# A looped block pipeline of the Delta rule and the last stage of a mixture of experts: fewer turns of the loop, and a stage written out

## What was changed

In the Delta rule the loops of GpSimd, ScalarE, VectorE and TensorE make four turns of eight blocks in place of sixteen turns of two (TensorE's is shown, the others change in the same way; the alternation of buffers stays). In the experts' last stage the loops are written out. Each block has its own semaphore for its four gathers, TensorE transposes straight from the gathered rows, and `z` and `centre` have two buffers each. TensorE's and VectorE's programs interleave block n + 1 with block n, and the output's semaphore is raised by the multiply itself.

```diff
-        scattered, gathered = ctx.semaphore("c_scattered", start=0), [ctx.semaphore(f"c_gathered{b}", start=0) for b in range(NB)]
+        scattered, gathered = ctx.semaphore("c_scattered", start=0), [ctx.semaphore(f"c_gathered{j}", start=0) for j in range(NB * NBLK)]
 ...
-            norm.allocate(scope)
-            back, tile = s3("back", [P, NT, D]), s3("back_tile", [P, 4, D])
-            z, y = s3("z", [P, KD, BLK]), s3("y", [P, KD, BLK])
+            square, std, rstd, eps = s3("norm_square", [P, KD, BLK]), s3("norm_std", [P, BLK]), s3("norm_rstd", [P, BLK]), s3("norm_eps", [P, 1])
+            back, y = s3("back", [P, NT, D]), s3("y", [P, KD, BLK])
+            z2, centre2 = ([s3(f"{w}{j}", [P, KD, BLK]) for j in range(2)] for w in ("z", "centre"))
+            BLOCKS, TILES = NB * NBLK, BLK // P
+            turn_ps, mean_ps, var_ps = bank[0:2], bank[2], bank[3]
             with nc.Block() as block:
                 @block.gpsimd
                 def _(pool):
-                    nc.gpsimd.memset(norm.eps[:], 1e-5).then_inc(eps_ready, 1)
+                    nc.gpsimd.memset(eps[:], 1e-5).then_inc(eps_ready, 1)
                     for t in range(NT):
                         nc.gpsimd.indirect_dma_start(back[:, t], None, io["sorted_out"][:, :],
-                                                     bass.IndirectOffsetOnAxis(ap=place[:, t:t + 1], axis=0)).then_inc(gathered[t // TB], 16)
+                                                     bass.IndirectOffsetOnAxis(ap=place[:, t:t + 1], axis=0)).then_inc(gathered[t // TILES], 16)
 
                 @block.sync
                 def _(sp):
-                    with sp.Fori(0, NB * NBLK) as n:
-                        sp.wait_ge(written, n + 1 + START)
-                        sp.dma_start(io["x2"][:, :, bass.ds(RES + n * BLK, BLK)], y[:]).then_inc(stored, 16)
+                    for n in range(BLOCKS):
+                        sp.wait_ge(y_done, n + 1 + START)
+                        sp.dma_start(io["x2"][:, :, RES + n * BLK:RES + n * BLK + BLK], y[:]).then_inc(stored, 16)
                     for edge in (0, RES + NB * T):
                         sp.dma_start(io["x2"][:, :, edge:edge + 2 * CH], y[:, :, 0:2 * CH]).then_inc(stored, 16)
-                    sp.wait_ge(stored, 16 * (NB * NBLK + 2) + START)
+                    sp.wait_ge(stored, 16 * (BLOCKS + 2) + START)
 
                 @block.tensor
                 def _(pe):
-                    with pe.Fori(0, NB * NBLK) as n:
-                        pe.wait_ge(y_copied, n + 1 + START)
+                    def turned_back(n):
+                        pe.wait_ge(gathered[n], 16 * TILES)
                         pe.wait_ge(z_ready, n + START)
                         for m in range(KD):
-                            for t in range(4):
-                                mm = nc.tensor.transpose(bank[m][:, P * t:P * t + P], tile[:, t, P * m:P * m + P], ident[:])
+                            for t in range(TILES):
+                                mm = nc.tensor.transpose(turn_ps[m][:, P * t:P * t + P], back[:, TILES * n + t, P * m:P * m + P], ident[:])
                         mm.then_inc(y_turned, 1)
-                        norm.tensor(pe, n, z, z_ready, n + 1, bank[2][:], bank[3][:])
+
+                    def mean(n):
+                        pe.wait_ge(z_ready, n + 1 + START)
+                        pe.wait_ge(centred, n + START)
+                        for k in range(KD):
+                            mm = nc.tensor.matmul(mean_ps[:], ones[:], z2[n % 2][:, k], start=(k == 0), stop=(k == KD - 1))
+                        mm.then_inc(mean_ready, 1)
+
+                    def variance(n):
+                        pe.wait_ge(squared, n + 1 + START)
+                        for k in range(KD):
+                            mm = nc.tensor.matmul(var_ps[:], ones[:], square[:, k], start=(k == 0), stop=(k == KD - 1))
+                        mm.then_inc(var_ready, 1)
+
+                    turned_back(0)
+                    mean(0)
+                    for n in range(BLOCKS):
+                        if n + 1 < BLOCKS:
+                            turned_back(n + 1)
+                        variance(n)
+                        if n + 1 < BLOCKS:
+                            mean(n + 1)
 
                 @block.scalar
                 def _(act):
                     act.wait_ge(eps_ready, 1 + START)
-                    for b in range(NB):
-                        act.wait_ge(gathered[b], 16 * TB)
-                        with act.Fori(0, NBLK) as i:
-                            n = i + NBLK * b
-                            act.wait_ge(y_turned, n + START)
-                            nc.scalar.copy(tile[:], back[:, bass.ds(4 * i + TB * b, 4)]).then_inc(y_copied, 1)
-                            norm.scalar(act, n, bank[3][:])
+                    for n in range(BLOCKS):
+                        act.wait_ge(centred, n + 1 + START)
+                        nc.scalar.activation(square[:], centre2[n % 2][:], ACT.Square).then_inc(squared, 1)
+                        act.wait_ge(var_ready, n + 1 + START)
+                        act.wait_ge(rstd_ready, n + START)
+                        nc.scalar.activation(std[:], var_ps[:], ACT.Sqrt, bias=eps[:]).then_inc(std_ready, 1)
 
                 @block.vector
                 def _(dve):
-                    with dve.Fori(0, NB) as b, dve.Fori(0, NBLK) as i:
-                        n = i + NBLK * b
-                        xb = batch_major(x)[:, :, bass.ds(PAD + b * (PAD + T) + i * BLK, BLK)]
+                    def residual(n):
+                        first = PAD + (n // NBLK) * (PAD + T) + (n % NBLK) * BLK
+                        xb = batch_major(x)[:, :, first:first + BLK]
                         dve.wait_ge(y_turned, n + 1 + START)
+                        dve.wait_ge(centred, max(n - 1, 0) + START)
                         for m in range(KD):
-                            last = nc.vector.tensor_tensor(z[:, m], bank[m][:], xb[:, m], ALU.add)
+                            last = nc.vector.tensor_tensor(z2[n % 2][:, m], turn_ps[m][:], xb[:, m], ALU.add)
                         last.then_inc(z_ready, 1)
+
+                    def centre(n):
+                        dve.wait_ge(mean_ready, n + 1 + START)
                         dve.wait_ge(z_ready, n + 1 + START)
+                        dve.wait_ge(y_done, max(n - 1, 0) + START)
+                        nc.vector.tensor_tensor(centre2[n % 2][:], z2[n % 2][:], mean_ps[:].unsqueeze(1).broadcast_to([P, KD, BLK]),
+                                                ALU.subtract).then_inc(centred, 1)
+
+                    residual(0)
+                    centre(0)
+                    for n in range(BLOCKS):
+                        if n + 1 < BLOCKS:
+                            residual(n + 1)
+                        dve.wait_ge(std_ready, n + 1 + START)
+                        dve.wait_ge(y_done, n + START)
+                        nc.vector.reciprocal(rstd[:], std[:]).then_inc(rstd_ready, 1)
+                        if n + 1 < BLOCKS:
+                            centre(n + 1)
+                        dve.wait_ge(rstd_ready, n + 1 + START)
                         dve.wait_ge(stored, 16 * n + START)
-                        norm.vector(dve, n, z, y[:], bank[2][:])
-                        dve.wait_ge(norm.done, n + 1 + START)
-                        dve.sem_inc(written, 1)
+                        nc.vector.tensor_tensor(y[:], centre2[n % 2][:], rstd[:].unsqueeze(1).broadcast_to([P, KD, BLK]), ALU.mult).then_inc(y_done, 1)
 ...
+    TURNS = 8
 ...
-                with pe.Fori(0, NBLOCKS // 2) as i:
-                    for p in range(2):
-                        n = 2 * i + p
+                with pe.Fori(0, NBLOCKS // TURNS) as i:
+                    for turn_of in range(TURNS):
+                        n, p = TURNS * i + turn_of, turn_of % 2
                         m = n + 1
                         u = n * CB
                         was, now = pe.snap(u + START), pe.snap(u + 1 + START)
```

More of the change, by code:

```diff
@@ L86, with __init__ @@
 class Norm:
-    def __init__(self, nc, ctx, name, ones, centred=True, buffers=True):
+    def __init__(self, nc, ctx, name, ones, centred=True):
         self.nc, self.name, self.ones, self.centred = nc, name, ones, centred
@@ L98, in __init__, with sb @@
         self.std_ready, self.done = sem("std_ready"), sem("done")
[L99 to L104, removed]
+        def sb(part, shape):
+            return ctx.enter_context(nc.sbuf_tensor(f"{name}_{part}", shape, F32))
         self.square, self.centre = sb("square", [P, KD, BLK]), sb("centre", [P, KD, BLK])
@@ L545, in experts @@
         r_hid_turned, r_hid_copied, r_down, r_out = (sem(n) for n in ("r_hid_turned", "r_hid_copied", "r_down", "r_out"))
-        y_copied, y_turned, z_ready, written, stored, eps_ready = (sem(n) for n in ("y_copied", "y_turned", "z_ready", "written", "stored", "eps_ready"))
```

(21 more changed lines are left out.)

## What the kernel has to compute

```python
# end of the experts: every token's row comes back from the order by expert
y = shared_out + routed_out
x = layernorm(x + y)
# the Delta rule, 16 heads of 64 x 64, along the tokens
def step(s, inp):
    qt, kt, vt, at, bt = inp
    s = s * at[..., None]
    u = einsum('bhd,bhdv->bhv', kt, s)
    s = s + bt[..., None, None] * (kt[..., None] * (vt - u)[..., None, :])
    out = einsum('bhdv,bhd->bhv', s, qt)
    return (s, out)
```

## Where the time went without the edit

| what | value |
|---|---|
| time, median of 3 runs | 4956.14 us (4954.43 to 4956.41) |
| the profiled execution | 4974.13 us, its span 4972.3 us |
| busy: TensorE, VectorE, ScalarE, GpSimd | 82%, 46%, 39%, 29% of the span |
| experts' last stage, first transpose to last output | 1776.03 to 1914.34 us |
| TensorE busy, 1800 to 1900 us (that stage) | 50.58 of 100 us, granted clock 0.59 |
| TensorE busy, 2000 to 2100 us (Delta rule) | 91.60 of 100 us, granted clock 1.00 |

### Profiler output for the unedited kernel

How to read it: one execution, slowest core, us unless ns; L and a number is a source line. 1 busy time by engine, 2 the same in 40 slices (tenths; PEclk the granted TensorE clock), 3 DMA queues, 4 the chain that set the end, 5 groups by cost and what they waited for, 6 DMA issues and landing times. The chain is left out here.

```text
span 4972.3 us, 149167 instructions
## 1 busy us (share of the span) xinstructions
PE 4087.4 (82%) x66016; PEld 2717.0 (55%) x66017; DVE 2290.4 (46%) x3437; ACT 1944.8 (39%) x2842; POOL 1426.8 (29%) x1335
## 2 busy tenths in 40 slices
PE   8887698776898843988888889888888888688865
PEld 4333243323445512877777777777777777333322
DVE  4333353332311133656655666566656665333344
ACT  2223123321111122555565556555655565211122
POOL 0000000000300021655565556555555565000000
PEclk9888899887799955999999999999999999898988
DMA  2000000002301112000000000000000000100000
GB/s 113 3 0 0 2 15 0 0 0 80 116 10 38 35 53 76 8 10 10 9 8 10 10 9 8 10 10 10 7 10 10 10 8 9 55 17 17 13 15 25
DMA packets 76385, 105.41 MB, mean 21 GB/s; under 512 B 7424, under 2 KB 58432, under 8 KB 73536
## 3 DMA queue, kind: packets, MB, share of 16 engines
q1 hardware_dynamic: 65600, 74.07, 4.4%
q10 hardware_dynamic: 7168, 14.17, 0.8%
q0 software_dynamic: 3072, 8.39, 0.5%
HBM read 68.69 MB, written 27.92 MB: 19 GB/s over the span
## 5 line engine op out<-in xcount | busy, mean ns | idle before, releaser
L589 POOL MEMSET c_zeros<- 128x256 f32 x1 | 0.3, 312 | 1210.2 <-POOLq L51 1210.2
L1441 DVE TENSOR_TENSOR d_rhs_lv<-d_qk,d_ex 128x256 f32<-128x256 f32 x386 | 242.6, 681 | 0.0
L2031 PE MATMUL f_bank<-f_y,f_w 128*128 128x512 f32 x512 | 228.4, 607 | 6.7 <-DVE f_y L2067 6.4
L1096 POOL TENSOR_TENSOR d_lhs_diag<-d_kb,d_ex 128x512 f32<-128x512 f32 x65 | 147.4, 2267 | 103.3 <-ACT d_exs L1233 98.6
L2031 PEld LDWEIGHTS f_bank<-f_y,f_w 128*128 128x128 f32 x512 | 100.5, 197 | 138.3 <-issue 127.9
L410 PE MATMUL l_bank<-y,w 128*128 128x512 f32 x256 | 130.8, 676 | 51.7 <-DVE y L452 51.7
L1714 PE MATMUL d_Y<-d_rhs_diag,d_lhs_diag 64*64 64x128 f32 x2048 | 83.7, 308 | 99.0 <-issue 53.9
L132 ACT ACTIVATE l_norm_square<-l_norm_centre 128x1024 f32<-128x1024 f32 x24 | 25.4, 1057 | 356.5 <-DVE l_norm_centre L145 356.5
L1470 DVE COPY_PREDICATED d_UQ<-d_level_masks,d_Z 128x256 f32<-128x256 uint32 x256 | 99.0, 438 | 140.2 <-issue 67.7
L1130 POOL TENSOR_TENSOR d_kqG<-d_qk,d_exs 128x1024 f32<-128x1024 f32 x64 | 152.5, 2383 | 0.0
L1668 PE MATMUL d_f<-d_rows,d_pick 64*128 64x128 f32 x1584 | 117.8, 289 | 39.8 <-DVE d_qk L1416 19.2
(11 more groups left out here) (360 smaller groups left out, 10856.0 us busy)
## 6 DMA issues: line engine op xcount, KB each, us to landing
sorted_in<-c_zeros SPq DMA_DIRECT2D x1, 5248.0 KB, 27.1
c_r_in<-sorted_in SPq DMA_DIRECT2D x40, 128.0 KB, 2.0
sorted_out<-c_r_y ACTq DMA_DIRECT2D x40, 128.0 KB, 1.7
c_gate<-in_expert_gate SPq DMA_DIRECT2D x9, 512.0 KB, 13.7
c_up<-in_expert_up SPq DMA_DIRECT2D x9, 512.0 KB, 14.4
c_down<-in_expert_down SPq DMA_DIRECT2D x9, 512.0 KB, 14.9
f_mid<-mid SPq DMA_DIRECT2D x9, 512.0 KB, 4.0
d_xb<-x SPq DMA_DIRECT2D x34, 128.0 KB, 2.5
```

The costliest lines, as they stand in the source:

```text
L1096: nc.gpsimd.tensor_tensor(lhs_diag[:], kb2[p][:, c], ex[:, 4], ALU.mult)
L1441: last = nc.vector.tensor_tensor(rhs_lv[:, l, :, j].rearrange("p h (m t) -> p h m t", t=half), blocks(qk2[p][:, c, :, j], half)[:, :, :, 1 ...
L2031: mm = nc.tensor.matmul(dst[m % 2][:], w[:, k, P * m:P * m + P], y2[:, k], start=(k == 0), stop=(k == KD - 1))
```

## On the chip

Run time went down by 2.5%.

| | median | lowest to highest |
|---|---|---|
| before | 4956.27 us | 4954.43 to 4958.24 |
| after | 4834.80 us | 4829.93 to 4838.16 |

The ratio is 0.9754, 95% interval 0.9737 to 0.9771: 121.5 us less. The profiled execution of before (4974.13 us) was slower than the timed ones and that of after (4834.11 us) was not, so the two spans differ by 140.0 us.

The account below looks back on a forecast made before the run. TensorE was taken to bound the Delta rule, and no engine the experts' last stage, a chain of eight blocks. Savings of 60 + 61 = 121 us off 4956 gave 4836 us, 8 in 10 between 4800 and 4880 us.

Parts of the forecast that it names:

- 60 us for the Delta rule: Delta rule loops: taking away 12 of 16 turns at some 5 us each saves 60 us.
- 61 us for the experts' last stage: Experts' last stage: earlier start and interleaved blocks end its tail at 1851 us against 1914.3 us, 61 us less.
- 4.3 us a turn of idle time: Delta rule, TensorE: idle time put down to issue, 38.3 us over nine turns from 2050 to 3300 us.
- the 0.77 us wait that stays: Delta rule, TensorE: wait at the same point inside the body, taken off each turn's gain.
- 1.5 us for the fallen clock: Delta rule, TensorE: added per turn because the first 32 products after a jump take 1.98 us instead of 1.10 us.
- some 5 us a jump: Delta rule, TensorE: saving per loop turn taken away, from idle issue time, less the wait that stays, plus the fallen clock.
- The range of 42 to 83 us for this term: Delta rule: bounds on the 60 us saving, from 3.5 to 6.9 us a turn.
- its upper bound, 6.9 us a turn: Delta rule: highest saving allowed per turn taken away, giving 83 us for the term.
- The way to a slower kernel: Delta rule: code fetching makes each jumpless block pay 5 us, 80 us more against 61 us less, 4975 us; slower 0.03.
- The start after four gathers: Experts' last stage: TensorE waits for four gathers, not sixteen, so first transposes can start 15 us earlier.
- the loop that remains: Experts' last stage: centring, square, variance 3.8, root, reciprocal and handovers, about 10.5 us a block; mean, residual, output hide beside it.
- a table load: Experts' last stage: one table load counted in the 61 us saving.

## Review

### Why the prediction was right

Forecast were 4836 us, 8 in 10 between 4800 and 4880 us; measured were 4834.8 us. That close a hit is partly luck: of the two terms, 60 us for the Delta rule and 61 us for the experts' last stage, one was too high in the medians and the other too low. The main causes of the 121.5 us are two, and each was run alone. The larger is the experts' last stage, above all the interleaving of its blocks: with only this stage changed the kernel took 4891.6 us, 69.1 us less. The other is TensorE's twelve jumps back fewer in the Delta rule: with only its loops changed the kernel took 4911.2 us, 49.5 us less.

- **TensorE's jump back costs the path, and its number counts.** The forecast took 4.3 us a turn of idle time in which TensorE waits for nothing that the profile shows (put down to issue; 3.5 us of it are the standing at the loop's end), less the 0.77 us wait that stays, plus 1.5 us for the fallen clock, for some 5 us a jump. The mechanism holds: with the changed loop on TensorE alone, and sixteen turns left on the other three engines, the kernel took 4911.6 us, as with all four loops changed (4911.2 us). With eight turns of four blocks 16.9 us of the gain were gone, 4.2 us for each jump more, and the Delta rule was 23.6 us longer in the trace, 5.9 us for each.
- **The size of a jump was read from a dear execution.** In the two profiled executions twelve jumps make 61.2 us (2220.9 against 2159.7 us for the Delta rule), and the forecast's 60 us is right for them. But the profiled execution of before took 4974.1 us, 18 us over the median of its timed ones. Its clock stayed low longer after each jump: worked out from the granted clock in the 12 us behind each, about 6.5 us at 1.2 GHz, against 4.7 and 5.3 us in two other kernels with sixteen turns, whose Delta rules took 2206.1 and 2217.1 us. That is not all of it, since the standings were longer in those two, 3.9 and 4.2 us on average against 3.6 us. In medians a jump is worth 4.1 us (3.4 to 5.0 us by the interval), 49.5 us in all. The range of 42 to 83 us for this term held it, near its lower end; its upper bound, 6.9 us a turn, came from no row.
- **What the sum of a jump is made of.** In the two profiled executions, TensorE's idle and busy time from the first to the last diagonal products changed so, per jump taken away: 5.1 us less standing for issue, 2.6 us less busy time at the higher clock, and 2.6 us that come back as waits, 0.8 us for ScalarE and 1.85 us for VectorE (31.3 us over twelve jumps). The forecast had 4.3 us of standing, 1.5 us for the clock and of the third only the 0.77 us; the 1.85 us that it left out are as much as the 1.9 us by which the first two were too low. That the sum came out at 5 us is luck in this part.
- **A longer body costs nothing.** The way to a slower kernel, that straight code must be fetched all the time and stands as often, is refuted: turns of two, four and eight blocks take 141.1, 277.6 and 549.4 us, a constant 68 us a block. The code is fetched all the time with short bodies too: the instruction queue that follows TensorE's loop moved 527 packets before and 500 after.
- **The start after four gathers gave what was forecast.** 15 us were expected from it. With the pipeline kept and sixteen gathers to a wait again, the stage lasted 101.7 us in place of 86.7 us, 15.0 us more, at the same pace a block; the whole kernel took 4902.5 us against 4891.6 us.
- **The pipeline gave more than forecast, and this is the term that was mis-sized.** Right was the loop that remains: centring, square, variance, root, reciprocal, with the rest beside it. Wrong was its length, 10.5 us with a variance of 3.8 us. Measured were 8.84 us on average: 10.1 us in the one interval of seven in which the variance did take 3.78 us, 8.3 to 8.4 us in the four in which it took 1.98 us. The forecast carried over the duration of a stage at a granted clock of 0.58; the interleaved stage has 0.84. The chain shrank twice, by overlap and then by the clock that the overlap gave TensorE. The stage ended 76.7 us earlier in the traces, not 61 us; of these 15.7 us, 11.6 come from the pace (7 times 1.66 us). Another 2 us were taken off the gain for a table load (1851 against 1914.3 us makes 63 us, not 61). Measured, this load of 1.28 us runs beside the first variance and costs nothing.
- **It is the interleaving that makes the pace.** With written-out loops, own semaphores, two buffers and transposes straight from the gathered rows, but one block after the other, a block took 16.4 us (before 17.05 us), the granted clock was 0.62, and the kernel took 4884.6 us: 40 us of the gain gone by the medians against the kernel before, 50 us by the two kernels' times as they stand, 53.1 us by the end of the stage in the traces.

Nothing after the two places gave much time back: the two parts alone add up to 118.6 us of 121.5 us, and the stretch behind the Delta rule's last diagonal products took 762.6 and 760.0 us.

### What to carry to other kernels

Price a loop's turn on the engine that bounds the stage only: the idle time put down to issue at its first instruction, plus the slow instructions behind it, less the wait that would stand there anyway; what the other engines' loops cost there may hide. When a chain of short operations is interleaved with the next block's, don't carry its matmul durations over: a TensorE that is kept busier may be granted its full clock, and the chain shrinks once more. Compare the profiled execution's own time with the timed ones before a term is read from it, since a dear execution prices each event too high.

### What the runs showed of the hardware

- A jump back over a long body cost TensorE 3.3 to 5.0 us of standing each time, in every kernel here, whatever the body's length. What it stands for was not isolated. In the 3.5 us ahead of the product at 2127.93 us one packet of instructions arrives, but this is the usual rate, 17 packets from 2060 to 2130 us. Nor do short bodies save fetches: the instruction queue that changed when TensorE's loop alone was changed (499 packets) moved 527 packets with fifteen jumps, 504 with seven and 500 with three.
- The Trainium skill, Advanced Engine Details and Errata, section Control Flow Timing, puts a compare-and-branch at about 108 ns. No row here shows the branch by itself; the standing around it was over thirty times that, so the price of the branch says little about the price of the turn. The Trainium skill, Advanced Engine Details and Errata, section ISA Cache, gives a line of 16 KB, 256 instructions, and 128 KB for TensorE; the traces agree with the line's size, with 527 packets for 8.63 MB on the queue before, 16.4 KB each.
- After such a standing the clock is at its lower level, 1.2 GHz, and how long varies from jump to jump within one execution. Two windows of before, from a jump's first product on:

```profile
2974.30:2980.30 6.00, 5.23 (x125) 5.09 (x127) 1.90 (x3) 0.00 (x0) 1.27 (x1) 0.50 0.02 5
2980.30:2986.30 6.00, 6.00 (x164) 4.12 (x165) 2.85 (x9) 2.45 (x4) 1.85 (x2) 0.80 0.10 25
...
3682.00:3688.00 6.00, 5.38 (x157) 4.97 (x161) 2.50 (x5) 0.32 (x1) 1.27 (x1) 0.72 0.02 5
3688.00:3694.00 6.00, 5.90 (x200) 4.26 (x191) 3.51 (x10) 2.13 (x4) 3.73 (x4) 1.00 0.09 27
```

  A share of 0.50 and then 0.80 is about 8.4 us at half the clock, 0.72 and then 1.00 about 3.4 us. Whether this makes the executions of one kernel differ was not shown. The slower executions of the kernel before are those of the lower mean clock (4952.68 us at 0.914, 4973.54 us at 0.910), 21 us apart; but with three jumps on TensorE in place of fifteen, and fifteen left on the others, four executions still lay 16 us apart, and with three jumps on all four engines 2 us, and 8 us in the changed kernel.
- The longer bodies of the other engines do cost fetches, and no time. The second instruction queue moved 18 packets before, 91 with the Delta rule's four loops changed (4911.2 us), and 18 again with TensorE's loop alone changed (4911.6 us).
